# A deformable convolution and a residual block: the x1 addition behind tap 1, a quarter of conv1 behind the next chunk's first transposes, and chunk loops written out

**Profile.** The page is one execution under the profiler, slowest core; times in us unless marked ns, Lnnn a source line. Parts: engine busy times, 40 slices in busy tenths (PEclk is TensorE's granted clock), DMA queues, the critical chain, the costliest instruction groups (busy, mean ns, idle before and its releaser), DMA issues. The chain is left out here.

```text
span 2833.3 us, 38210 instructions
## 1 busy us (share of the span) xinstructions
PE 2391.2 (84%) x12442; PEld 1714.7 (61%) x12442; DVE 2237.7 (79%) x4777; ACT 1295.3 (46%) x2245; POOL 1374.5 (49%) x1262
## 2 busy tenths in 40 slices
PE   4599888868989999899999998888888869999930
PEld 3355555535555666566666665555555869999930
DVE  7688988977878888788788887888886865566665
ACT  3455445445545455455455444444443333333345
POOL 1465656645555556555565655666664003333300
PEclk8799999989999999999999999999999989999965
DMA  8999999988989999989899998999997321111179
GB/s 287 369 358 364 365 357 336 369 288 314 352 325 360 361 350 344 340 322 359 334 359 355 345 340 313 354 350 338 346 343 263 127 72 55 58 56 56 37 303 408
DMA packets 279391, 831.09 MB, mean 293 GB/s; under 512 B 25916, under 2 KB 59708, under 8 KB 278468
## 3 DMA queue, kind: packets, MB, share of 16 engines
q0 software_dynamic: 165888, 604.05, 56.9%
q1 hardware_dynamic: 113348, 225.20, 22.5%
HBM read 743.67 MB, written 85.48 MB: 293 GB/s over the span
## 5 line engine op out<-in xcount | busy, mean ns | idle before, releaser
L479 POOL DMA_INDIRECT G<-pixel_pairs,quad_c x1152 | 1212.3, 1052 | 873.4 <-PE psT L1236 566.9
L1003 DVE SCALAR_TENSOR_TENSOR G<-G,wts_c 128x256 f32<-128x256 f32 (+1 forms) x2304 | 1256.0, 614 | 154.8 <-DMA G<-pixel_pairs,quad_c 151.1
L1149 PE MATMUL psD<-ST,wconv 128*128 128x512 f32 x2304 | 1087.4, 617 | 0.0
L1149 PEld LDWEIGHTS psD<-ST,wconv 128*128 128x128 f32 x2304 | 438.9, 201 | 445.1 <-issue 445.1
L584 ACT ACTIVATE G<-G,wts_c 128x256 f32<-128x256 f32 x1152 | 489.9, 497 | 477.2 <-DVE G L1003 476.4
L1236 PE MATMUL psT<-idn,G 128*128 128x128 f32 x2304 | 333.1, 292 | 232.5 <-ACT G L584 230.7
L643 ACT ACTIVATE ST<-psT 128x1024 f32<-128x1024 f32 x288 | 294.3, 1022 | 463.9 <-PE psT L1236 463.2
L1236 PEld LDWEIGHTS psT<-idn,G 128*128 128x128 f32 x2304 | 281.1, 150 | 303.5 <-ACT G L584 200.5
L1137 PE MATMUL psF<-pl,qw 128*128 128x256 f32 x1872 | 262.6, 294 | 13.4 <-DVE pl L842 10.8
L1137 PEld LDWEIGHTS psF<-pl,qw 128*128 128x128 f32 x1872 | 238.9, 190 | 38.1 <-issue 17.9
L1549 PE MATMUL psG<-po,qw 128*128 128x256 f32 x1440 | 227.8, 287 | 25.0 <-POOL po L1400 25.0
(11 more groups left out here) (220 smaller groups left out, 2434.8 us busy)
## 6 DMA issues: line engine op xcount, KB each, us to landing
xx<-in_x SPq DMA_DIRECT2D x56, 512.0 KB, 5.0
pixel_pairs<-yT SPq DMA_DIRECT2D x104, 256.0 KB, 6.8
G<-pixel_pairs,quad_c POOLq DMA_INDIRECT x1152, 6.7
x<-x1c SPq DMA_DIRECT2D x32, 512.0 KB, 5.3
h<-h1c SPq DMA_DIRECT2D x32, 512.0 KB, 8.6
out<-h SPq DMA_DIRECT2D x16, 1024.0 KB, 17.1
xf<-x SPq DMA_DIRECT2D x24, 640.0 KB, 8.9
area<-h SPq DMA_DIRECT2D x24, 640.0 KB, 4.0
```

The source lines that it names most:

```text
L479: pool.indirect_dma_start(out=G[:, i % RING, :], out_offset=None, in_=tbl[d.b].rearrange("y x q c -> (y x) (q c)"), in_offset=bass.Indirec ...
L1003: dve.scalar_tensor_tensor(g[:, 0:w], g[:, w:2 * w], wts_c[:, d.p, q * NG + i:q * NG + i + 1], g[:, 0:w], ALU.mult, ALU.add).then_inc(d_ma ...
L1149: ins = pe.matmul(psD[:, oc, :], wconv[:, t, k, oc * 128:(oc + 1) * 128], ST[:, k % 3, t, :], start=(k == 0 and t == 0), stop=(k == TAPS - ...
```

**Old kernel.**

| what | value |
|---|---|
| median of 3 runs | 2828.99 us (2826.62 to 2830.62) |
| the profiled execution | 2835.05 us, span 2833.3 us |
| PE busy | 2391.2 us (84%) |
| DVE busy | 2237.7 us (79%) |
| ACT busy | 1295.3 us (46%) |
| POOL busy | 1374.5 us (49%) |
| mean granted TensorE clock | 0.929 |
| gathers into G (L479) | 1152, 6.7 us from issue to landing |
| multiply-add on G (L1003, DVE) | 1256.0 us busy, 154.8 us idle before |
| transposes of G (L1236, PE) | 333.1 us busy, 232.5 us idle before, 230.7 of it until ACT's scaling of G |
| x1 addition (L866, DVE) | 32 of 1224 ns, 111.8 us idle before, all until PE's psD (L1149) |

**Computes.**

```python
# layer 0: deformable convolution of the group-normalised x, added to x
om = conv(gn(x), w_off) + b_off                 # 27 channels: 18 offsets, 9 masks
ys, xs = off_y + row + ki, off_x + column + kj  # for each of the 9 taps
sampled = bilinear(gn(x), ys, xs) * sigmoid(om[18:27])
x = x + einsum('bckhw,ock->bohw', sampled, w_conv)
# layer 1: residual block of ternary 3x3 convolutions, added to x
out1 = relu(batchnorm(conv3x3(gn(x), ternary_quantize(w1)), gamma1, beta1))
out2 = batchnorm(conv3x3(out1, ternary_quantize(w2)), gamma2, beta2)
x = x + relu(out1 + out2)
```

**Patch.** In the steps that have a loop, every chunk is now written out (for all engines' programs). The x1 addition of the chunk before moves from behind tap 0 to behind tap 1 of the next chunk (at a batch's end it stays where it was). The third quarter of conv1, (1, 0), moves from tap 8 to tap 0 of the next chunk, directly ahead of the fourth, (1, 1).

```diff
@@ schedule
-                    walk(eng, at, 3 if 0 < s < NB - 1 else 7 if s == NB else 5)
+                    walk(eng, at, NR - 1)
...
-            F_UNITS = {0: [(1, 1)], 5: [(0, 0)], 6: [(0, 1)], 8: [(1, 0)]}
-            F_UNITS_FIRST = {0: [(1, 1)], 6: [(0, 0), (0, 1)], 8: [(1, 0)]}
+            F_UNITS = {0: [(1, 0), (1, 1)], 5: [(0, 0)], 6: [(0, 1)]}
+            F_UNITS_FIRST = {0: [(1, 0), (1, 1)], 6: [(0, 0), (0, 1)]}
...
                                 dve.memset(pause[:, 2 * k + q - 1:2 * k + q], 0.0)
-                            if k == 0 and not d.first:
+                            if k == 1 and not d.first:
                                 finish_deform(d.b, d.r - 1, d.n - 1, 1 - d.p, d.half if d.p else d.half - 1)
```

**Forecast.** TensorE was taken to nearly bound batches 1 to 3, with DMA engines 0.93 busy. Savings of 48 us (24 chunks), 5 us (batch 0) and 10 us (loops) sum to 63 us, giving 2766 us, range 2735 to 2806.

**After the run.** New time over old: 0.9758, so faster.

The kernel takes 2764.2 us after the change (median of 3, 2760.9 to 2764.37) against 2828.99 us before: a ratio of 0.9758, with an interval of 0.9726 to 0.9791.

The account below looks back on a forecast made before the run.

Parts of the forecast that it names:

- one regular hole per chunk at tap 1: Deformable stretch, batches 1 to 3: TensorE idles 2.84 us for scaled samples before tap 1's transposes; 2.0 us per chunk counted.
- Both moves together give about 48 us in batches 1 to 3: Conv1's third quarter fills the hole, VectorE mixes tap 1 during tap 8: 2.0 us on each of 24 chunks, 48 us.
- No new wait of size: At tap 0: the x1 addition, one 1.22 us operation, must precede tap 0's bank write; no sizeable new wait expected.
- Batch 0 gives 5 us: Batch 0, without conv1 and nearer to the DMA limit, was to give 5 us more.
- The loops written out give 10 us: Chunk loops: removing two VectorE pauses at loop boundaries (12.7 us) and register arithmetic, counted as 10 us.
- The DMA engines leave room for little more: Deformable stretch: 348 GB/s against batch 0's 358 leaves about 2.8%, 1.8 us of a 64 us chunk.
- The feared cost, fetching the longer program: All engines fetch longer code over busy DMA engines: a microsecond on 32 chunks, about 2850 us; chance of slower 0.08.
- The stages behind do not change: After the deformable stretch: the conv2 and output stages were to stay as they were.

**Why the prediction was right in its sum and wrong in one of its main steps.**

The forecast was 2766 us; the measured time is 2764.2 us. **The main cause of the measured outcome is the move of conv1's third quarter: made alone it saved 45 of the about 65 us.**

- **TensorE nearly bounds the deformable stretch, with one regular hole per chunk at tap 1, of which 2.0 us a chunk can be had.** Right about the hole. A chunk is 8 rows of an image and goes through nine taps; chunks 8 to 31 are those that have conv1 beside them. Ahead of the transposes of tap 1, TensorE stood idle for 62.6 us in these 24 chunks before (2.6 us each) and for 2.3 us after. The idle time ahead of all transposes of these chunks fell by only 34 us (138.4 to 104.4), as waits at other taps grew. After the change TensorE is 386.2 of 400 us busy around batch 2 (374.6 before).
- **Both moves together give about 48 us in batches 1 to 3, since VectorE can mix tap 1 while tap 8 of the chunk before still runs.** The size was somewhat high and the cause mostly wrong. This is the step that failed. With both moves and the loops kept, the kernel took 46 us less in all, and in its trace the stretch from the start of chunk 8 to the start of chunk 31 was 34 us shorter (1499.8 to 1465.8 us). With the x1 addition moved alone, VectorE's wait for tap 8 fell from 99.9 to 22.9 us and TensorE's hole at tap 1 closed, but 50 us of its idle time came back at taps 3 to 5, VectorE's wait for gathers rose from 129.4 to 185.3 us, and the kernel gained 18 us. What carries the gain is conv1's third quarter. Moved alone it gave 45 us, as much as both moves (46 us): the hole at tap 1 closed, and taps 3 to 5 stayed as they were. Tap 8 and the next chunk's transposes no longer stand behind 3.2 us of its matmuls; these also had to wait for VectorE to empty psF, the accumulator of conv1, but that wait came to 9.2 us in all over the stretch. Whether the earlier end of tap 8 or the filled hole pays is open. With the loops written out and the quarter moved, the kernel took 2763.3 us with the x1 addition in its old place and 2773.3 us with it moved, five runs each, spread over 16 us; their ratios to before, 0.9772 and 0.9776, are the same within their intervals.
- **No new wait of size.** Wrong. The wait that was thought possible, of tap 0's matmuls for the x1 addition, appears nowhere in the trace. But over the deformable stretch VectorE's waits for gathers grew by 41 us (129.4 to 170.4).
- **Batch 0 gives 5 us.** It gave 10 us (chunk 1 to chunk 8: 465.6 to 455.5 us), and here it is the x1 move that pays: with it alone that stretch took 457.2 us, with the quarter alone 463.7 us, as batch 0 has no conv1.
- **The loops written out give 10 us.** Written out alone, they gave 13 us by the medians and 11 us by the ratio (0.996, 0.9941 to 0.9979), close to VectorE's two pauses at back edges, the jumps from the end of a loop's body to its start, 12.7 us together. Behind these pauses TensorE stood idle for 6.02 and 4.80 us, and the gathers stopped with it.
- **The DMA engines leave room for little more, as batch 0 ran at 358 GB/s.** That figure was no limit: around batch 2 they came to 364 GB/s at a share of 0.96, from 348 at 0.93. No run isolates what the DMA engines cost.
- **The feared cost, fetching the longer program**, did not show. The instruction queues moved 1.93 MB instead of 1.83, and the loops written out alone made the kernel faster.
- **The stages behind do not change.** Right. From the start of chunk 31 to the end of the span it is 710.3 us before (2833.3 - 2123.05) and 707.1 us after (2762.4 - 2055.29), and this stretch still has chunk 31 in it.

That the sum came within 2 us is partly luck. The moves brought less than forecast in batches 1 to 3, batch 0 and the loops brought more, and the loops and the quarter together brought 7 to 11 us more than the sum of the two made alone, a difference that the intervals do not settle.

**What to carry to other kernels.**

A wait that a trace shows is worth its length only if no other wait stands behind it. Here VectorE's wait for tap 8 went, 77 us of it, and TensorE's hole moved from tap 1 to taps 3 to 5. Before moving work out of the way of a wait, look at what the next operations wait for: in batch 3 the samples of tap 1 had not even landed. Ask instead which work on the bounding engine stands ahead of the operation that frees buffers, and move that to where the engine has a hole. When several edits land together, take them apart one by one: here one carried 45 us, one 11 to 13 us, and the third nothing measurable beside them.

**What the runs showed of the hardware.**

- The two back edges of the loops that showed a pause cost VectorE 6.45 and 6.25 us, and the traces of the kernels with the loops written out have no such pause. The DMA engines fell to 31 GB/s in the 6 us behind one of them.
- Behind these two stalls TensorE also ran slower. After 6.02 and 4.80 us of idle time its eight transposes took 1.97 us each time, where they take 1.04 us in an unbroken stretch, and the granted clock was 0.50, the lower of its two levels (1.2 GHz of 2.4). After the 2.84 us of idle time that ended at 1251.44 us the clock stayed at 1.00 and the transposes took 1.09 us. Windows of the kernel before (length, busy PE, PEld, DVE, ACT, POOL; PEclk, DMA share, GB/s):

```profile
841.50:846.00 4.50, 4.45 (x17) 3.96 (x18) 4.34 (x7) 1.03 (x1) 1.39 (x2) 0.50 0.53 159
...
1377.10:1382.00 4.90, 4.86 (x19) 4.39 (x20) 4.75 (x9) 1.02 (x1) 1.78 (x2) 0.50 0.57 174
```

- Over the kernel TensorE's busy time fell by 23.0 us (2391.2 to 2368.2) for the same 12442 matmuls, while the mean granted clock rose from 0.929 to 0.939. So about a third of the 70.9 us by which the span became shorter is work done faster, and the rest is idle time. The two stalls at the back edges are not what made the difference: with the loops alone written out, busy time stayed at 2391.2 us and the clock at 0.928, and with the quarter alone moved, busy time fell to 2374.9 us.
